# A six-stage Perceiver kernel: another second self attention, keys turned by DMA in the first cross attention, another order of work in the second one

## The diff under test

In `x0` the eight transposes of a step and VectorE's copy out of PSUM go; SyncE issues one transposing DMA from `k_stack` to `keysT`, which gets its own semaphore for each of two buffers. `k_stack` has two buffers, and VectorE stacks keys two steps ahead, behind the context's split and the norm.

```diff
 @block.sync
+def turn(n, s, at):
+    sp.wait_ge(k_stacked, n + 1)
+    if at >= 2:
+        sp.wait_ge(scores_ready, 4 * n - 4)
+    sp.sem_inc(turn_begun, 1)
+    sp.dma_start(keysT[:, s % 2, :, :], k_stack[:, s % 2, :, :, :].rearrange("p h s d -> p (h s d)"),
+                 transpose=True).then_inc(keys_turned[s % 2], 16)
+def body(n, s, at):
+    if at + 2 * SLOTS < STEPS:
+        load_next(n + SLOTS, s, at)
+    if at + 2 < STEPS:
+        turn(n + 2, (s + 2) % SLOTS, at + 2)
 @block.tensor
 def body(n, s, at):
-    pe.wait_ge(keys_ready, n + 1)
+    pe.wait_ge(keys_turned[s % 2], 8 * (n - s % 2) + 16)
...
-    if at + 1 < STEPS:
-        turn(n + 1)
 @block.vector
 def stack(n, s):
...
-        dve.wait_ge(turned, n)
+        dve.wait_ge(keys_turned[s % 2], 8 * (n - s % 2))
 def body(n, s, at):
-    if at + 1 < STEPS:
-        stack(n + 1, (s + 1) % SLOTS)
     split_ctx(n + 4, s)
...
-    if at + 1 < STEPS:
-        take_turned(n + 1, s + 1)
     if s % 2 == 0 and at + 3 < STEPS:
         norm_two(n + 2)
+    if at + 2 < STEPS:
+        stack(n + 2, (s + 2) % SLOTS)
```

```diff
 @block.tensor
 for s in range(2):
-    for w in range(UNITS):
-        for quarter in range(STEPS):
-            unit(s, s, w, quarter)
+    for w in range(2):
+        keys_of(0, s, w)
+def body(k, u, prep):
+    for i in range(NC * NT):
+        s, w = i // 2 % 2, i % 2
+        if i < UNITS:
+            values_of(k, s, w)
+        elif prep:
+            keys_of(k + 1, s, w)
+        if i == 0:
+            pe.wait_ge(keys_hi_ready, 2 * k + 2)
+        if prep or i <= UNITS:
+            score(k, u, i, g.bank[0:4], i)
+        else:
...
+            score(k, u, i, g.bank[4 * (i % 2):4 * (i % 2) + 4], i - 1)
```

```diff
+def score(n):
+    if n:
+        pe.wait_ge(probs_ready, n)
+    for kt, at in ((1, 0), (0, L)):
+        for j in range(J):
+            rows = slice(32 * j, 32 * j + B_HD + 1)
+            wide = P * (kt + 1)
+            pe.matmul(g.bank[j][:, at:at + wide], k_pad[rows, n, kt * P:(kt + 1) * P],
+                      q_pad[rows, n, 0:wide], start=(kt == 1), stop=False, skip_group_check=True)
+    for j in range(J):
+        last = pe.matmul(g.bank[j][:, P:SEEN], ident16[:, :], ..., start=False, stop=True, skip_group_check=True)
+    last.then_inc(scores_ready, 1)
...
+for i in range(B_KV):                     # vector: the peaks
+    dve.wait_ge(tops_ready, i + 1)
+    for t in range(NT):
+        last = dve.tensor_reduce(..., g.psum[:, at:at + 4, t * L:t * L + L - t * P], AX, ALU.max)
...
+for n in range(B_KV):                     # scalar
+    act.wait_ge(scores_ready, n + 1)
+    if n >= 2:
+        act.wait_ge(pv_done, n - 1)
+    act.activation(probs[:, n % 2, :, :], g.psum[:, 0:4, 0:SEEN], ACT.Exp).then_inc(probs_ready, 1)
-attention_core(nc, g, "a1c_", B_H // 2, 1.0, ...)
```

More of the change, by code:

```diff
@@ L293, in _, with load_next @@
             def _(sp):
[L294 to L301, removed]
+                def turn(n, s, at):
[5 more added lines that the diff above has]
+                                 transpose=True).then_inc(keys_turned[s % 2], 16)
+                def load_next(n, s, at):
+                    row = (n + SLOTS) % MT if isinstance(n, int) else n + SLOTS - (MT if at >= MT else 0)
+                    sp.wait_ge(ctx_split, n + 1)
+                    load_context(sp, s, row)
+                for n in range(2):
+                    load_next(n, n, n)
+                for n in range(2):
+                    turn(n, n, n)
+                for n in range(2, SLOTS):
+                    load_next(n, n, n)
+                def body(n, s, at):
[3 more added lines that the diff above has]
+                        turn(n + 2, (s + 2) % SLOTS, at + 2)
+                turns(sp, body, MT // SLOTS - 3)
             @block.gpsimd
@@ L325, in values @@
                     last.then_inc(v_projected, 1)
[L327 to L333, removed]
                 def score(n, s, half, grp):
@@ L364, in _ @@
                 keys(0, 0, 0, k_part)
-                keys(1, 1, 0, turn_bank[:, 0:HW])
-                values(0, 0, turn_bank[:, HW:2 * HW])
+                keys(1, 1, 0, spare_bank[:, 0:HW])
+                values(0, 0, spare_bank[:, HW:2 * HW])
                 pe.wait_ge(k_copied, 1)
@@ L551, in _ @@
                 stack(0, 0)
+                stack(1, 1)
                 split_ctx(2, 2)
@@ L908, in stage_attn1 @@
[L908 to L914, removed]
+        kT = sb("kT", [P, L], F32)
@@ new lines, in stage_attn1 @@
+        q_pad = sb("q_pad", [P, B_KV, L], F32)
+        k_pad = sb("k_pad", [P, B_KV, L], F32)
+        v_pad = sb("v_pad", [P, NT, B_KV, 2 * B_HD], F32)
+        ones_pad = sb("ones_pad", [P, 2, 2 * B_HD], F32)
+        mask = sb("mask", [P, 2, P], F32)
+        mask16 = sb("mask16", [P, 2, 2, P], BF16)
+        ident16 = sb("ident_bf16", [P, P], BF16)
+        peak = sb("peak", [P, NT, B_H], F32)
+        peakT = sb("peakT", [B_H, L], F32)
+        probs = sb("probs", [P, 2, J, SEEN], F32)
+        inverse = sb("inverse", [P, 2, L], F32)
@@ L915, in prefetch @@
+        ORDER = list(range(0, B_KV, 2)) + list(range(1, B_KV, 2))
+        acc = g.bank[4:8]
         def prefetch(sp):
[L916 to L919, removed]
+            sp.dma_start(wk[:, :, :], A["a1_wk"]).then_inc(wk_loaded, 16)
+            sp.dma_start(wq[:, :, :], A["a1_wq"]).then_inc(wq_loaded, 16)
+            sp.dma_start(wv[:, :, :], A["a1_wv"]).then_inc(wv_loaded, 16)
@@ L921, in stage_attn1, with _ @@
         stage_layernorm(nc, g, "ln_a1_", prefetch)
         with nc.Block() as block:
+            @block.sync
+            def _(sp):
+                sp.wait_ge(k_cleared, 1)
+                sp.wait_ge(k_taken, 1)
+                sp.dma_start(keys_dram, kT[:, :]).then_inc(k_stored, 16)
+                sp.wait_ge(k_stored, 16)
+                for j in range(J):
+                    sp.dma_start(k_pad[32 * j:32 * j + B_HD, :, :],
+                                 keys_dram.rearrange("(n d) k -> d n k", d=B_HD)).then_inc(k_placed, 16)
+                sp.wait_ge(q_taken, 2)
+                for j in range(J):
+                    sp.dma_start(q_pad[32 * j:32 * j + B_HD, 1::2, :],
+                                 q_pad[32 * j + B_HD:32 * j + 2 * B_HD, 0::2, :]).then_inc(q_placed, 16)
+                sp.dma_start(wo[:, :, :], A["a1_wo"]).then_inc(wo_loaded, 16)
+                sp.wait_ge(q_placed, 16 * J)
+                sp.wait_ge(peak_taken, 1)
+                for j in range(J):
+                    sp.dma_start(q_pad[32 * j + B_HD:32 * j + B_HD + 1, :, :],
+                                 peakT[B_KV * j:B_KV * j + B_KV, :]).then_inc(peak_placed, 16)
@@ L933, in _, with tops @@
+                pool.wait_ge(v_cleared, 1)
+                for a in range(2):
+                    last = pool.memset(ones_pad[:, a, a * B_HD:(a + 1) * B_HD], 1.0)
+                last.then_inc(v_cleared, 1)
             @block.tensor
             def _(pe):
[L935 to L942, removed]
+                def tops(i):
+                    n = ORDER[i]
+                    if i >= 2:
+                        pe.wait_ge(tops_read, i - 1)
+                    banks = g.bank[4 * (i % 2):4 * (i % 2) + 4]
+                    for t in range(NT):
+                        for j in range(J):
+                            pe.matmul(banks[j][:, t * L:t * L + L - t * P],
+                                      q_pad[32 * j:32 * j + B_HD, n, t * P:(t + 1) * P],
+                                      k_pad[32 * j:32 * j + B_HD, n, t * P:L], start=(t == 0), stop=False,
+                                      skip_group_check=True)
+                    for j in range(J):
+                        last = pe.matmul(banks[j].rearrange("p (t k) -> p t k", t=NT)[:, :, 0:P], ident16[:, :],
+                                         mask16[:, 0, :, :], start=False, stop=True, skip_group_check=True)
+                    last.then_inc(tops_ready, 1)
@@ new lines, in score @@
+                def score(n):
+                    if n:
+                        pe.wait_ge(probs_ready, n)
+                    for kt, at in ((1, 0), (0, L)):
+                        for j in range(J):
+                            rows = slice(32 * j, 32 * j + B_HD + 1)
+                            wide = P * (kt + 1)
+                            pe.matmul(g.bank[j][:, at:at + wide], k_pad[rows, n, kt * P:(kt + 1) * P],
+                                      q_pad[rows, n, 0:wide], start=(kt == 1), stop=False, skip_group_check=True)
+                    for j in range(J):
+                        last = pe.matmul(g.bank[j][:, P:SEEN], ident16[:, :],
+                                         mask16[:, 1, :, :].rearrange("p a k -> p (a k)"), start=False, stop=True,
+                                         skip_group_check=True)
+                    last.then_inc(scores_ready, 1)
@@ new lines, in weigh @@
+                def weigh(n):
+                    pe.wait_ge(probs_ready, n + 1)
```

(134 more changed lines are left out.)

185 lines of the change are left out of this document (85 added, 100 removed).

## The computation

```python
x = x + L0_xattn(layernorm(x), ctx)   # x0: 32 heads of 16, q and k each RMS-normed per head, softmax over 4096 keys
x = x + L0_attn(layernorm(x)); x = x + L0_ffn(layernorm(x))
x = x + L1_xattn(layernorm(x), ctx)   # x1: 16 heads of 32, q and output projections on an int8 grid
x = x + L1_attn(layernorm(x))         # a1, below
x = x + L1_ffn(layernorm(x))

def L1_attn(x, wq, wk, wv, wo):       # 32 query heads of 16, 8 key/value heads, each used by 4 query heads
    q, k, v = heads(x @ wq, 32), repeat(heads(x @ wk, 8), 4), repeat(heads(x @ wv, 8), 4)
    scores = q @ k.T / sqrt(16)
    amask = where((j >= i - 256) & (j < i), -1e10, 0)      # 256 rows: every earlier key is hidden
    return softmax(scores + amask) @ v @ wo
```

## Where the time went without the edit

| | before |
|---|---|
| median of 3 runs | 1645.35 us (1645.32 to 1645.55) |
| the profiled execution, its own time | 1643.54 us |
| its span in the trace | 1641.4 us |
| PE busy / DVE busy / ACT busy | 1500.4 / 1118.6 / 821.9 us |
| granted TensorE clock, mean | 0.952 |

### Profiler output for the unedited kernel

The page is one execution under the profiler, slowest core; times in us unless marked ns, Lnnn a source line. Parts: engine busy times, 40 slices in busy tenths (PEclk is TensorE's granted clock), DMA queues, the critical chain, the costliest instruction groups (busy, mean ns, idle before and its releaser), DMA issues. The chain is left out here.

```text
span 1641.4 us, 33418 instructions
## 1 busy us (share of the span) xinstructions
PE 1500.4 (91%) x12154; PEld 1138.3 (69%) x12158; DVE 1118.6 (68%) x1946; ACT 821.9 (50%) x1302; POOL 190.8 (12%) x128
## 2 busy tenths in 40 slices
PE   5999999999979899999849999958999699889998
PEld 3677776777745389999738777735665455689997
DVE  5766666666632478888674777766998376466664
ACT  2677777777741454444222222217887166355452
POOL 0000000000010323333221111110000034000000
PEclk8999999999989989999969999978999799899999
DMA  3111111111020065454124333218774200376662
GB/s 135 40 42 36 44 38 40 39 38 38 13 104 6 12 237 176 168 183 158 39 107 135 112 112 115 103 52 178 171 174 103 84 1 1 111 260 212 216 218 74
DMA packets 59560, 169.27 MB, mean 103 GB/s; under 512 B 6370, under 2 KB 22546, under 8 KB 55891
## 3 DMA queue, kind: packets, MB, share of 16 engines
q1 hardware_dynamic: 59492, 168.36, 32.8%
HBM read 149.41 MB, written 17.33 MB: 102 GB/s over the span
## 5 line engine op out<-in xcount | busy, mean ns | idle before, releaser
L457 ACT ACTIVATE x_probs<-psum 128x1024 f32<-128x1024 f32 x256 | 248.2, 1022 | 12.9 <-PE psum L340 3.7
L175 PE MATMUL psum<-m_x_hi,m_gu_hi 128*128 128x256 f32 (+1 forms) x816 | 233.3, 286 | 5.4 <-DVE m_h L2141 2.8
L176 PE MATMUL psum<-m_x_hi,m_gu_lo 128*128 128x256 f32 (+1 forms) x816 | 232.2, 285 | 0.0
L177 PE MATMUL psum<-m_x_lo,m_gu_hi 128*128 128x256 f32 (+1 forms) x816 | 231.9, 284 | 0.0
L175 PE MATMUL psum<-x_w_hi,x_ctx_hi 128*128 128x256 f32 (+1 forms) x640 | 211.8, 331 | 10.8 <-DVE x_ctx_lo L484 10.8
L176 PE MATMUL psum<-x_w_hi,x_ctx_lo 128*128 128x256 f32 (+1 forms) x640 | 194.9, 305 | 0.0
L177 PE MATMUL psum<-x_w_lo,x_ctx_hi 128*128 128x256 f32 (+1 forms) x640 | 194.6, 304 | 0.0
L1337 DVE TENSOR_REDUCE x_peaks<-psum 128x2048 f32 (+1 forms) x64 | 146.7, 2291 | 56.7 <-PE psum L1273 56.7
L175 PEld LDWEIGHTS psum<-x_w_hi,x_ctx_hi 128*128 128x128 f32 x640 | 121.4, 190 | 74.4 <-issue 59.0
L175 PEld LDWEIGHTS psum<-m_x_hi,m_gu_hi 128*128 128x128 f32 (+1 forms) x816 | 153.2, 188 | 8.1 <-DVE m_h L2141 3.2
L176 PEld LDWEIGHTS psum<-m_x_hi,m_gu_lo 128*128 128x128 f32 (+1 forms) x816 | 153.2, 188 | 1.2
(11 more groups left out here) (294 smaller groups left out, 2851.8 us busy)
## 6 DMA issues: line engine op xcount, KB each, us to landing
m_gu_raw<-in_m_gu SPq DMA_DIRECT2D x18, 1408.0 KB, 6.0
m_gu_raw<-in_m_gu SPq DMA_DIRECT2D x32, 768.0 KB, 4.3
x_k_stack<-x_keys_dram SPq DMA_DIRECT2D x45, 512.0 KB, 6.9
x_ctx_raw<-in_ctxT SPq DMA_DIRECT2D x64, 256.0 KB, 2.6
m_dn_raw<-in_m_down SPq DMA_DIRECT2D x16, 768.0 KB, 4.3
m_dn_raw<-in_m_down SPq DMA_DIRECT2D x18, 512.0 KB, 3.8
x_ctx_raw<-in_ctxT SPq DMA_DIRECT2D x16, 512.0 KB, 4.0
x_keys_dram<-x_keys_hi SPq DMA_DIRECT2D x16, 512.0 KB, 3.2
```

Of the source, the lines that this page charges most:

```text
L175: pe.matmul(out, a[0], b[0], start=start, stop=False, skip_group_check=True)
L176: pe.matmul(out, a[1], b[0], start=False, stop=False, skip_group_check=True)
L177: return pe.matmul(out, a[0], b[1], start=False, stop=stop, skip_group_check=True)
L457: act.activation(probs[:, grp, :], g.psum[:, 2 + 2 * (grp % 2):4 + 2 * (grp % 2), :].rearrange("p b n -> p (b n)"), ACT.Exp).then_inc(prob ...
```

## Measured

Faster: a run takes 4.4% less time than it did.

The changed kernel takes 1572.89 us (median, 1570.52 to 1574.83) against 1645.34 us: a ratio of 0.9562, with a 95% interval of 0.9543 to 0.9582, or 72 us less. Two of its four runs took 1574.7 and 1574.8 us and two 1570.5 and 1571.1; the profiled execution is the one of 1574.83 us, and its span in the trace is 1573.0 us.

The account below looks back on a forecast made before the run. The prediction took TensorE to bound both cross attentions and VectorE the new self attention's peaks' reductions. Stage savings add: 1645 - 49 - 15 - 25 = 1556 us, range 1535 to 1625.

Parts of the forecast that it names:

- First cross attention, 25 us forecast: First cross attention: removing eight transposes per step saves 35 us over 64 steps, reduced to 25 for a slightly late DMA.
- the lateness: First cross attention: the transposing DMA, with about 4 us available, was taken to land slightly late.
- The danger it named: First cross attention: turned keys landing late make TensorE wait; each microsecond beyond 4 costs 32 us in all.
- The forecast's way to slower: First cross attention: transposing DMA takes about 10 us, 192 us come back, kernel 1738 us; chance of slower 0.12.
- Second self attention, 49 us forecast: Second self attention: the 81 us item loop gives way to a peaks' round and score rounds, saving 49 us.
- a peaks' round of 14 us bound by VectorE: Second self attention: reducing 8 groups of 1536 scores takes 8 x 1.7, some 14 us, bound by VectorE.
- eight score rounds of 2.7 us: Second self attention: eight rounds of score, exponential and hand-over, 22 us, because score banks are single.
- DMA latencies of the length of a context load: Second self attention: turning and placing peaks, and keys going through DRAM, add latencies near 2.6 us.
- Second cross attention, 15 us forecast: Second cross attention, first pass: value units leaving the prologue and a faster last chunk save 15 us.
- four value units of about 3 us: Second cross attention, first pass: four value units leave the prologue and run under the last chunk's reductions.
- its tail at the reductions' own pace: Second cross attention, first pass: the last chunk's tail alternates banks and runs at the reductions' 2.29 us.

## Looking back

### Why the prediction was right on the whole, and where its parts were off

The forecast was 1556 us, as 1645 less 49 for the second self attention, 15 for the second cross attention and 25 for the first. The kernel took 1572.9: faster, by 72 us instead of 89.

The main cause of the gain is work taken off TensorE in two stages that its time bounds. The larger part is the second self attention: with only its old form put back the kernel took 1610.9 us instead of 1572.9, and the stage 111.7 us instead of 82.1 (77 in other profiles of the changed stage). That its old loop was bound by TensorE was shown by leaving out half of its values' matmuls: TensorE's time on them fell by 13.8 us, the loop by 13.2. The other part is the first cross attention: with eight idle transposes per step put back on TensorE, and nothing else, that stage took 478.5 us instead of 452.3, as long as before the change (479.2), and the kernel 1597.9 us.

*First cross attention, 25 us forecast, 26.9 measured.* The step was that TensorE is never idle, that removing its transposes is worth 0.55 us in each of 64 steps, 35 in all, and that the transposing DMA, given about 4 us, would be slightly late and cost 10 of them. That TensorE's time binds was right; the lateness was not: the DMA lands 3.1 us after its issue, inside a budget of about 4.6, and the score matmuls and their weight loads waited for it 3.7 us in 64 steps. The gain was smaller too: a step that waits for nothing went from 6.77 to 6.32 us, 0.45 less rather than 0.55, or 29 us over 64 steps. The scores had started 0.68 us behind the start of the last product, with the transposes between them; they now start 0.21 us behind it, where the transposes had started 0.12 behind it. So the forecast came near by luck, with two terms that were off in opposite directions. The danger it named is real: with each DMA held back until about 2.7 us ahead of the scores that read its keys, the score matmuls waited 29.3 us for the same 3.1 us landings and the kernel took 1602.0 us. The forecast's way to slower, by which the DMA takes 10 us and the kernel 1738, falls.

*Second self attention, 49 us forecast, 30.6 measured.* This step was off most, in its sizes. In place of an item loop of 81 us the forecast had a peaks' round of 14 us bound by VectorE and eight score rounds of 2.7 us, 22 in all. That leaves 45 us, and the other 4 have no price in it; the rest of the stage did fall by 4.8 us, from 31.7 to 26.9. The forecast named DMA latencies of the length of a context load too, but took nothing off for them. The peaks' round took 22 us, because TensorE ran it at a granted clock of 0.50: a group took 2.56 us of TensorE against 1.82 of VectorE. It stood behind a wait of 1.86 us for the keys. With that wait filled by matmuls whose results nobody reads, the round ran at the full clock and its reductions took 13.96 us, the forecast's number; so they did in three profiles of the same stage without any filling, in which the wait happened to be 0.78 us. There the whole stage took 77 us, 35 less than before. Between the rounds the peaks were turned and placed by DMA, 5.1 us. The score rounds took 27.8 us: 3.02 us each in the steady part, since score, exponential and hand-over follow each other strictly. From the first exponential to the second it was 4.2 us and to the third 3.7, behind scores at the lower clock.

*Second cross attention, 15 us forecast, 8.1 measured.* The forecast took four value units of about 3 us out of the way of the first reduction. One of them still stands ahead of it, since the loop projects a unit before it scores: the first reduction came 8.2 us sooner, near three units. The last chunk was to give the rest, with its tail at the reductions' own pace. It did: its last four reductions follow each other without a gap, and the chunk was 2.4 us shorter. But the seven chunks ahead of it were 1.8 us longer in the new order, which the forecast did not have, so that from the first reduction to the last some half a microsecond was left. What lengthened them is not shown. With the old order put back the kernel took 1580.8 us and the stage 480.3, with the first reduction 8.3 us later again, so the gain is real and not the clock's.

### What to carry to other kernels

Price what is taken off an engine only after the rows show that this engine has no gaps in that stage; then an idle copy of the removed work, put back, tells this engine's time from a wait: here the stage went back from 452.3 to 478.5 us. A DMA that replaces engine work needs its lead counted from the last write of its source to the first read of its result: 3.1 us was nearly free with 4.6 us from issue to use, and cost 29 us of waits with about 2.7. When a stage is rebuilt into few dependent rounds, price the waits between the rounds too: here placing the peaks took 5.1 us, a round ran at a granted clock of 0.50 behind a wait for keys, and the old, overlapped loop had run at 1.00.

### What the runs showed of the hardware that was not expected

A transposing DMA from SBUF to SBUF of 128x1024 f16 (256 KB) lands 3.1 us after its issue, not much behind the 2.7 us of a plain 256 KB context load in the same trace, though it moves in small packets. The DMA view of the changed kernel from 200 to 300 us:

```profile
DMA packets 19078, 8.26 MB, mean 83 GB/s; under 512 B 17136, under 2 KB 17136, under 8 KB 19070
...
x_ctx_raw<-in_ctxT SPq DMA_DIRECT2D x16, 256.0 KB, 2.8
x_keysT<-x_k_stack SPq DMA_TRANSPOSE x16, 3.2
```

The same window of the kernel before, without transposing DMAs, has 224 packets under 512 B; what is left is about 1060 for each of 16 transposes. The context loads beside them hardly suffer: 2.7 us in the median over the stage, against 2.6 before. The Trainium skill, "DMA: Bandwidth & Descriptors", section "Latency and other measured facts", gives 261 GB/s as the effective rate of a transposing DMA whose middle dimension is not contiguous, and about 350 to 400 GB/s for the contiguous case; as an estimate from that page 256 KB would then take 0.7 to 1.0 us. The trace's 3.1 us is counted from issue to landing, and no run here splits it into the transfer and the rest.

TensorE can be busy 17.00 of 17 us at the lower of its two clock levels: the granted clock stood at 0.50 through the peaks' round in one profile and at 1.00 in others with the same matmuls. What differed ahead of the round was the wait, 1.86 us against 0.78 us or a filled one; where it was 0.78 us, the projection ahead of it had also been slower, 8.1 to 8.2 us against 7.07. The Trainium skill, "TensorE: Matmul & The Clock Gate", section "HAM oscillation — how this bites in real kernels", describes a wait for DMA between groups of matmuls after which the next group starts at the lower clock, and advises work that leaves no such gap. The peaks' round agrees with it in kind (0.50 behind the wait, 1.00 with the wait filled), but here the fall showed only from the second set of matmuls on: the set right behind the wait still took 0.94 us, the next one 1.67. The score rounds settle less. Behind a wait of 4.4 us that was filled, the first one's scores took 0.94 us, and behind the next wait, 1.54 us for ScalarE and not filled, the second one's took 1.36. But with the first of these waits left empty (3.89 us) the first one's scores took 0.94 us in one profile and 1.66 in another.
